# Feed-forward of a post-norm transformer layer: the eight residual additions of each token half move to every second first-layer step

## The chip, the cores and the metric

The program runs on the 8 cores of one Trainium2 chip. Each core takes one sequence of the batch of 8 and runs the same instructions on it; the cores exchange nothing. The metric is the device time of the slowest core in microseconds (us). The engines of a core work from queues of their own and wait for one another by semaphores: PE multiplies matrices (PEld loads its weights), DVE works on vectors, ACT computes functions and scaled copies, SP issues nearly all of the transfers from memory (DMA). POOL does almost nothing here.

## The reference, cut to what matters

```python
# x: 8 sequences x 2048 tokens x 1024
x = layernorm(x + attention(x))            # 8 heads of 256, low-rank keys and values
# feed-forward on the result
h   = x @ W1.T + scale * (x @ m1.T) + b1   # 4096 hidden; m1, m2: outer products of 16 tokens' rows
h   = gelu(h)
out = h @ W2.T + scale * (h @ m2.T) + b2
x   = layernorm(x + out)                   # the "x +" is the residual
```

## The kernel before

The first part (attention and its layer norm) leaves its result in memory as `z1d`, transposed: 1024 features by 2048 tokens. The feed-forward takes the tokens in two halves of 1024 (`tb` = 0, 1). Every float32 operand of a matrix product is split into two parts, A and B, that are multiplied one after the other; ACT writes the A part, DVE the B part.

In one half there are 32 **first-layer steps** (F1; `hc` = 0 to 31), each of which makes 128 hidden rows: PE multiplies 32 times into one of two PSUM tiles (`psHa`, `psHb`; L707). For each step, DVE adds the rank-one term (`add_m1`, L988), ACT takes the gelu (`hf`, L1245) and writes `hA` (L1249), and DVE writes `hB` (L994). Beside it, ACT and DVE split the weights of the step after next (`w1A` L1212, `w1B` L968) out of a staging tile `w1f` with two places, which SP fills (L369).

Four F1 steps make a **group**. Behind each group from the second on come 8 **second-layer tiles** (F2, one for each 128 output features), which multiply the hidden rows of the group before (`psOa`, `psOb`; L725). For each tile, ACT and DVE prepare weights (`w2f` L975, `w2A` L1234, `w2B` L980), and DVE adds the product to the running sum `r2` (L1009). The order is written out by hand in `ffn_order`: F1 0 to 3, F1 4 to 7, F2 of group 0, F1 8 to 11, F2 of group 1, and so on. Every engine goes through this one order in its own queue. On DVE and ACT the third step of a group (`hc % 4 == 2`) also splits one `w2` tile ahead.

The residual is added in eight chunks of 128 features, one by one, through one staging tile `sqf`. The table `RESID` names the step in which each chunk is added. SP issues the load of a chunk at the step before, and from the second chunk on it first waits until the chunk before has been added, since there is only one `sqf`:

```python
# SP, at each F1 step hc
load_w1(k + 2)                     # L369, waits until DVE has split w1 of step k
if hc + 1 in RESID:                # L400, waits v_zr: the chunk before has been added
    load_residual(tb, RESID.index(hc + 1))
# DVE, at each F1 step hc
add_m1(k); split_w1(k + 2); split_h(k)
if hc in RESID:
    add_residual(tb, RESID.index(hc))      # L1015: r2 chunk + sqf
if hc % 4 == 2 and hc > 4:
    split_w2(next_tile(k) + 2)
```

`RESID` also stands in two conditions that decide from which F2 tile on `add_r2` waits for the chunk's addition, and for which partial sum `add_residual` waits. Both are orders within DVE's own queue.

Of the kernel before, what the change touches and what calls it, by code (L numbers as in the profile page):

```python
# [65 lines left out]


ZSTEP = (0, 1, 3, 4, 6, 7, 9, 10)
RESID = (12, 13, 14, 16, 17, 18, 20, 21)


def norm_index(n):
# [10 lines left out]
def build_nc():  # L83
# [183 lines left out]
    def sync_program(e):  # L267
# [97 lines left out]
        def load_w1(n):  # L365
            ge(e, v_w1, n - 1)
            if n >= HCN and n % HCN in (2, 3):
                e.wait_ge(v_zb, DC * (n // HCN + 1))
            e.dma_start(out=w1f[:, (n % 2) * D:(n % 2 + 1) * D], in_=w1p[n % HCN]).then_inc(s_w1[n % 2], 16)  # L369
# [23 lines left out]
        def load_residual(tb, d):  # L393
            if d > 0:
                e.wait_ge(v_zr, DC * tb + d)
            elif tb > 0:
                e.wait_ge(v_ln2, 4 * DC * tb)
            else:
                e.wait_ge(v_w2f, 3)
            e.dma_start(out=sqf[:], in_=z1d[d * 128:(d + 1) * 128, tb * TB:(tb + 1) * TB]).then_inc(s_r2, 16)  # L400
# [23 lines left out]
        for kind, k in ffn_order():  # L424
            tb = k // (HCN if kind == "F1" else NG * DC)
            if kind == "F1":
# [5 lines left out]
                if k + 2 < NTB * HCN:  # L432
                    load_w1(k + 2)
                if hc + 1 in RESID:
                    load_residual(tb, RESID.index(hc + 1))
                if k == 1:
# [297 lines left out]
    def vector_program(e):  # L734
# [242 lines left out]
        def split_w2(m):  # L977
            ws = slice((m % 3) * 512, (m % 3 + 1) * 512)
            e.wait_ge(a_w2, m + 1)
            e.scalar_tensor_tensor(w2B[:, ws], w2f[:, ws], CS, w2A[:, ws],  # L980
                                   op0=ALU.mult, op1=ALU.subtract).then_inc(v_w2)
# [15 lines left out]
        def add_r2(m):  # L997
# [7 lines left out]
            else:  # L1005
                e.wait_ge(v_r2, m - DC + 1)
                if RESID[d] <= 4 * g + 7:
                    e.wait_ge(v_zr, DC * tb + d + 1)
                e.tensor_add(rs, psO[m % 2][:], rs).then_inc(v_r2)  # L1009

        def add_residual(tb, d):
            rs = r2[:, d * TB:(d + 1) * TB]
            e.wait_ge(s_r2, 16 * (DC * tb + d + 1))
            e.wait_ge(v_r2, NG * DC * tb + DC * (RESID[d] // 4 - 1))
            e.tensor_add(rs, rs, sqf[:]).then_inc(v_zr)  # L1015
# [23 lines left out]
        for kind, k in ffn_order():  # L1039
            if kind == "F1":  # L1040
# [7 lines left out]
                if 5 <= k <= 6:  # L1048
                    split_w2(k - 5)
                if hc in RESID:  # L1050
                    add_residual(tb, RESID.index(hc))
                if hc % 4 == 2 and hc > 4:
# [323 lines left out]
```

## Time and profile before

| | us |
|---|---|
| time of three runs | 1925.31, 1931.88, 2032.73; median 1931.88 |
| the profiled execution, its time | 1932.0 |
| its slowest core (core 2), first to last instruction | 1930.5 |
| the other cores | 1900.6 to 1917.8 |
| core 2 busy: PE, DVE, ACT | 1710.4 (89%), 1203.5 (62%), 993.5 (51%) |

All rows below are of core 2 of the profiled execution, if nothing else is said, in us from the first instruction. The feed-forward proper begins at about 825 us. A plain group of it (four F1 steps and eight F2 tiles) takes about 60 us.

### The profile page before, as it was taken

The page shows a single profiled execution, that of the slowest core. Times are in us where ns is not written, and L with a number is a line of the kernel's source. Part 1 is how long each engine was busy: PE and PEld are TensorE (multiplying, and loading weights), DVE is VectorE, ACT ScalarE, POOL GpSimd, SP SyncE. Part 2 cuts the span into 40 slices and gives each one's busy share as a digit, 9 for nine tenths or more (in the row PEclk, how much of TensorE's full clock was granted, in tenths as well). Part 3 has the DMA queues.
Part 4 walks back from the last instruction along what each step waited for, and adds up shares of the span by engine and source line. Part 5 has one row for each costly group of instructions (what it writes and reads, how often), then busy time and mean ns, then how long its engine had stood idle before and what let it go on. Part 6 is the DMA issues. An engine that isn't in the chain of part 4 may idle for free.

```text
span 1930.5 us, 22419 instructions; the slowest of 8 cores (1900.6 to 1930.5 us)
## 1 busy us (share of the span) xinstructions
PE 1710.4 (89%) x6768; PEld 1217.8 (63%) x6768; DVE 1203.5 (62%) x1342; ACT 993.5 (51%) x1469; POOL 2.5 (0%) x7
## 2 busy tenths in 40 slices
PE   6898999988989977099997799999999977999994
PEld 3674555645645644077786687776678766877772
DVE  2666797888887882446545555565665554566454
ACT  1555797688787671236434334455354343345341
POOL 0000000000000000000000000000000000000000
PEclk9998997999997998599998899999999989999997
DMA  7434300003012002532322222233143222222112
GB/s 223 136 89 150 96 12 6 7 9 96 9 24 78 9 17 79 154 104 73 100 85 79 98 85 96 69 119 111 33 159 96 74 90 101 86 88 75 49 39 87
DMA packets 73189, 153.91 MB, mean 80 GB/s; under 512 B 14680, under 2 KB 18792, under 8 KB 73072
## 3 DMA queue, kind: packets, MB, share of 16 engines
q1 hardware_dynamic: 68464, 144.09, 24.5%
q10 hardware_dynamic: 4608, 8.39, 1.2%
q8 instruction: 58, 0.95, 0.2%
q14 instruction: 59, 0.48, 0.1%
HBM read 127.16 MB, written 16.83 MB: 75 GB/s over the span
## 4 chain that ended last, share of the span: by engine, by line
PE 68%; DVE 9%; ACT 8%; issue 7%; DMA 6%; SPq 1%; DVEq 0%; ACTq 0%
PE psOa L725 10%; PE psHa L707 10%; PE psHb L707 9%; PE psOb L725 9%; PE psSb L564 3%; DMA w1f<-w1p 2%; PE psUb L576 2%; PE psUb L577 2%; PE psSa L564 2%; PE psUa L576 2%; PE psUa L577 2%; ACT hf L1245 2%; PE psYa L622 1%; ACT xr L1173 1%; PE psHb L687 1%
## 5 line engine op out<-in xcount | busy, mean ns | idle before, releaser
L905 DVE SCALAR_TENSOR_TENSOR eB<-eA,xr 128x1024 fp32r<-128x1024 f32 x256 | 310.3, 1220 | 38.7 <-ACT eA L1177 22.1
L1212 ACT ACTIVATE w1A<-w1f 128x1024 fp32r<-128x1024 f32 x64 | 67.8, 1059 | 325.0 <-DMA w1f<-w1p 126.1
L725 PE MATMUL psOa<-hA,w2A 128*128 128x512 f32 x512 | 169.6, 414 | 59.0 <-DVE r L1009 55.8
L1173 ACT ACTIVATE xr<-psSa,Ub 128x1024 f32<-128x1024 f32 x128 | 144.1, 1126 | 70.5 <-PE psSa L564 66.3
L1225 ACT ACTIVATE hf<-evb,z1cols 128x128 f32<-128x128 f32 x500 | 158.3, 387 | 20.7 <-DVE hB L994 20.7
L725 PE MATMUL psOa<-hB,w2B 128*128 128x512 f32 x512 | 165.2, 405 | 0.0
L1234 ACT ACTIVATE w2A<-w2f 128x512 fp32r<-128x512 f32 x128 | 80.5, 629 | 158.3 <-PE psOa L725 68.1
L725 PE MATMUL psOb<-hA,w2A 128*128 128x512 f32 x512 | 160.3, 394 | 0.0
L707 PE MATMUL psHb<-zA,w1A 128*128 128x512 f32 x512 | 157.9, 390 | 2.7 <-DVE w1B L968 2.7
L707 PE MATMUL psHa<-zA,w1A 128*128 128x512 f32 x512 | 158.0, 390 | 0.8 <-DVE w1B L968 0.8
L725 PE MATMUL psOb<-hB,w2B 128*128 128x512 f32 x512 | 157.8, 389 | 0.0
L707 PE MATMUL psHa<-zB,w1B 128*128 128x512 f32 x512 | 157.7, 389 | 0.0
L707 PE MATMUL psHb<-zB,w1B 128*128 128x512 f32 x512 | 157.6, 389 | 0.0
L725 PEld LDWEIGHTS psOa<-hA,w2A 128*128 128x128 f32 x512 | 100.5, 199 | 87.7 <-issue 67.2
L1173 ACT ACTIVATE xr<-psSb,Ub 128x1024 f32<-128x1024 f32 x128 | 143.7, 1123 | 13.8 <-PE psSb L564 13.0
L994 DVE SCALAR_TENSOR_TENSOR hB<-hA,hf 128x1024 fp32r<-128x1024 f32 x64 | 78.4, 1225 | 92.9 <-ACT hA L1249 92.9
L968 DVE SCALAR_TENSOR_TENSOR w1B<-w1f,w1A 128x1024 fp32r<-128x1024 f32 x64 | 78.0, 1219 | 60.4 <-ACT w1A L1212 60.4
L725 PEld LDWEIGHTS psOa<-hB,w2B 128*128 128x128 f32 x512 | 101.2, 198 | 22.4
L975 DVE TENSOR_TENSOR w2f<-w2f,hf 128x512 f32<-128x512 f32 x125 | 86.5, 692 | 41.9 <-ACT hf L1225 34.9
L707 PEld LDWEIGHTS psHb<-zA,w1A 128*128 128x128 f32 x512 | 95.9, 188 | 23.7 <-issue 3.9
L725 PEld LDWEIGHTS psOb<-hA,w2A 128*128 128x128 f32 x512 | 96.0, 188 | 23.0 <-issue 3.5
L707 PEld LDWEIGHTS psHa<-zA,w1A 128*128 128x128 f32 x512 | 95.8, 188 | 21.9 <-issue 2.1
(203 smaller groups left out, 3005.0 us busy)
## 6 DMA issues: line engine op xcount, KB each, us to landing
w1f<-w1p SPq DMA_DIRECT2D x64, 512.0 KB, 4.8
w2f<-w2p SPq DMA_DIRECT2D x128, 256.0 KB, 2.7
sqf<-z1d SPq DMA_DIRECT2D x20, 512.0 KB, 4.3
wqs<-wq SPq DMA_DIRECT2D x16, 512.0 KB, 8.1
xf<-xT SPq DMA_DIRECT2D x16, 512.0 KB, 4.8
wos<-woT SPq DMA_DIRECT2D x16, 512.0 KB, 4.5
xqb<-xT SPq DMA_DIRECT2D x32, 256.0 KB, 5.1
z1d<-xqb SPq DMA_DIRECT2D x32, 256.0 KB, 4.2
```

What stands on the lines that cost most here:

```text
L564: mm = e.matmul(psS[u % 2][:, j * 512:(j + 1) * 512], ks[:, kc * 128:(kc + 1) * 128], QS[:, h * T + qi * QBS:h * T + (qi + 1) * QBS], star ...
L576: e.matmul(psU[hq % 2][:], VTA[:, vs], eA[:, es_], start=(kp == 0 and j == 0), stop=False)
L577: mm = e.matmul(psU[hq % 2][:], VTB[:, vs], eB[:, es_], start=False, stop=(kp == 7 and j == 1))
L707: mm = e.matmul(h_bank(k)[:, half * 512:(half + 1) * 512], w[:, ws], halves(z, c, half), start=(c == 0 and w is w1A), stop=(c == DC - 1 an ...
L725: mm = e.matmul(psO[s][:, half * 512:(half + 1) * 512], w[:, ws], halves(hh, slot, half), start=(q == 0 and w is w2A), stop=(q == 3 and w ...
L905: e.scalar_tensor_tensor(eB[:, ss], eA[:, ss], -(CS - 1.0), xr[:, ss], op0=ALU.mult, op1=ALU.add).then_inc(v_eb)
L968: e.scalar_tensor_tensor(w1B[:, ws], w1f[:, ws], CS, w1A[:, ws], op0=ALU.mult, op1=ALU.subtract).then_inc(v_w1)
L975: e.tensor_add(w2f[:, ws], w2f[:, ws], even_tmp(m)).then_inc(v_w2f)
L994: e.scalar_tensor_tensor(hB[:, hs], hA[:, hs], -(CS - 1.0), hf[:], op0=ALU.mult, op1=ALU.add).then_inc(v_h)
L1173: e.activation(out=xr[:, ss], in_=psS[u % 2][:], func=AF.Exp, bias=Ub[:, col:col + 1], scale=1.0).then_inc(a_x)
L1225: op = e.activation(out=even_tmp(m)[:, q * 128:(q + 1) * 128], in_=evb[:, i * 256 + o:i * 256 + o + 128], func=AF.Copy, scale=z1cols[:, b ...
L1234: e.activation(out=w2A[:, ws], in_=w2f[:, ws], func=AF.Copy, scale=CS - 1.0).then_inc(a_w2)
```

## The change

The table of steps is replaced. Nothing else differs.

```diff
-RESID = (12, 13, 14, 16, 17, 18, 20, 21)
+RESID = (12, 14, 16, 18, 20, 22, 24, 26)
```

Chunks 0 to 7 were added at three steps running, three more and two more; now one is added at the first and third step of each of four groups. The instructions of PE, ACT and POOL keep their order. On DVE the additions move (names: `psHa`, `psHb` begin a step, `r` is `r2`). DVE in the first half, from step 12 on, before:

```order
L988 SCALAR_TENSOR_TENSOR psHa<-ubc,z1cols,psHa 128x1024
L968 SCALAR_TENSOR_TENSOR w1B<-w1f,w1A 128x1024
L994 SCALAR_TENSOR_TENSOR hB<-hA,hf 128x1024
L1015 TENSOR_TENSOR r<-r,sqf 128x1024
L988 SCALAR_TENSOR_TENSOR psHb<-ubc,z1cols,psHb 128x1024
L968 SCALAR_TENSOR_TENSOR w1B<-w1f,w1A 128x1024
L994 SCALAR_TENSOR_TENSOR hB<-hA,hf 128x1024
L1015 TENSOR_TENSOR r<-r,sqf 128x1024
L988 SCALAR_TENSOR_TENSOR psHa<-ubc,z1cols,psHa 128x1024
```

DVE at the same place in the changed kernel:

```order
L988 SCALAR_TENSOR_TENSOR psHa<-ubc,z1cols,psHa 128x1024
L968 SCALAR_TENSOR_TENSOR w1B<-w1f,w1A 128x1024
L994 SCALAR_TENSOR_TENSOR hB<-hA,hf 128x1024
L1015 TENSOR_TENSOR r<-r,sqf 128x1024
L988 SCALAR_TENSOR_TENSOR psHb<-ubc,z1cols,psHb 128x1024
L968 SCALAR_TENSOR_TENSOR w1B<-w1f,w1A 128x1024
L994 SCALAR_TENSOR_TENSOR hB<-hA,hf 128x1024
L988 SCALAR_TENSOR_TENSOR psHa<-ubc,z1cols,psHa 128x1024
L968 SCALAR_TENSOR_TENSOR w1B<-w1f,w1A 128x1024
L994 SCALAR_TENSOR_TENSOR hB<-hA,hf 128x1024
L1015 TENSOR_TENSOR r<-r,sqf 128x1024
L980 SCALAR_TENSOR_TENSOR w2B<-w2f,w2A 128x512
```

Step 13 has lost its addition, and step 14 adds the second chunk instead of the third, still ahead of the `w2B` split. SP's queue at the steps 12 to 15 of the same half and the F2 tiles behind them, before (`w1f` and `w2f` are weights, `sqf` a residual chunk):

```order
L369 DMA w1f<-w1p 128x1024
L400 DMA sqf<-z1d 128x1024
L369 DMA w1f<-w1p 128x1024
L400 DMA sqf<-z1d 128x1024
L369 DMA w1f<-w1p 128x1024 x2
L400 DMA sqf<-z1d 128x1024
L375 DMA w2f<-w2p 128x512 x8
```

The same place of SP's queue in the changed kernel:

```order
L369 DMA w1f<-w1p 128x1024 x2
L400 DMA sqf<-z1d 128x1024
L369 DMA w1f<-w1p 128x1024 x2
L400 DMA sqf<-z1d 128x1024
L375 DMA w2f<-w2p 128x512 x8
```

Before, the `w1f` loads for steps 15 and 16 each stood directly behind a residual load. Now the loads for steps 14 and 15 go together ahead of the residual load, and the one for step 16 stands behind it; the second residual load of the group stands behind the load for step 17.

## Rows read from the trace of the kernel before

**Rows 1.** Busy times by stage: core 2's attention part, then groups by their first hc.

```profile
core 2: us, PE busy (x) PEld busy (x) DVE busy (x) ACT busy (x) POOL busy (x), PEclk, DMA share, GB/s
0.00:850.00 850.00, 718.15 (x2602) 429.96 (x2603) 593.81 (x681) 529.49 (x590) 2.50 (x7) 0.92 0.25 72
918.82:978.65 59.83, 58.30 (x257) 47.97 (x257) 34.47 (x36) 27.37 (x52) 0.00 (x0) 1.00 0.32 100
978.65:1051.08 72.43, 61.27 (x257) 49.87 (x257) 37.86 (x39) 27.01 (x52) 0.00 (x0) 0.91 0.26 80
1051.08:1122.82 71.74, 61.25 (x258) 49.83 (x257) 37.65 (x39) 27.02 (x52) 0.00 (x0) 0.93 0.29 96
1122.82:1185.54 62.72, 60.10 (x258) 49.04 (x257) 36.36 (x38) 27.15 (x52) 0.00 (x0) 0.97 0.23 73
1185.54:1245.38 59.84, 58.31 (x258) 47.98 (x257) 34.19 (x36) 27.38 (x52) 0.00 (x0) 1.00 0.32 99
...
1522.35:1594.45 72.10, 60.61 (x258) 49.46 (x257) 37.92 (x39) 27.01 (x52) 0.00 (x0) 0.91 0.25 81
1594.45:1665.63 71.18, 61.21 (x258) 49.80 (x257) 37.66 (x39) 27.02 (x52) 0.00 (x0) 0.93 0.29 97
1665.63:1728.35 62.72, 60.06 (x257) 48.98 (x257) 36.37 (x38) 27.15 (x52) 0.00 (x0) 0.97 0.24 76
```

**Rows 2.** Waits by engine and releaser, from 650 us on: us in total, times, longest.

```profile
ACT w1A L1212 <- DMA w1f<-w1p: 126.1, 13, 19.6
...
PE psOa L725 <- DVE r L1009: 55.8, 14, 11.5
```

**Rows 3.** Waits of the DMA queue SP, whole span.

```profile
SPq L395 <- DVE r L1015: 194.4, 14, 18.1
```

**Rows 4.** The chain that ended last (start us, us, what), around step 12, both halves.

```profile
978.65 7.27 PE psHa L707 x32
...
991.16 1.23 DVE r L1015
992.45 0.33 SPq L400
...
992.86 5.97 DMA w1f<-w1p
...
1547.61 7.71 DMA w1f<-w1p
```

**Rows 5.** PE in order of time: second-layer tiles that waited [idle before].

```profile
956.61 0.70 PE L725 MATMUL psOa<-hA,w2A 128*128 128x512 f32 x2 [1.53 <-DVE r L1009]
...
1026.36 1.19 PE L725 MATMUL psOa<-hA,w2A 128*128 128x512 f32 x2 [9.95 <-DVE r L1009]
```

**Rows 6.** PE's 16 matmuls after the second of these waits: busy, granted clock.

```profile
1026.36:1032.95 6.59, 6.59 (x17) 0.56 0.29 80
```

**Rows 7.** DVE in order of time: step 10's end, a second-layer fold, step 12's end.

```profile
945.77 0.68 DVE L980 SCALAR_TENSOR_TENSOR w2B<-w2f,w2A 128x512 fp32r<-128x512 f32 x1
948.01 1.29 DVE L988 SCALAR_TENSOR_TENSOR psHb<-ubc,z1cols,psHb 128x1024 f32<-128x1024 f32 x1 [1.56 <-PE psHb L707]
...
957.38 0.69 DVE L975 TENSOR_TENSOR w2f<-w2f,hf 128x512 f32<-128x512 f32 x1 [0.32 <-ACT hf L1225]
...
993.34 1.29 DVE L988 SCALAR_TENSOR_TENSOR psHb<-ubc,z1cols,psHb 128x1024 f32<-128x1024 f32 x1 [0.97 <-PE psHb L707]
```

**Rows 8.** Landing times of the w1f loads, by line (L369).

```profile
DMA to landing us min/median/max: 3.3/4.8/9.4
```

**Rows 9.** Landing times of the residual loads, by line (L400).

```profile
DMA to landing us min/median/max: 3.8/4.3/6.1
```

**Rows 10.** Page, DMA issues: KB each, median us to landing.

```profile
w2f<-w2p SPq DMA_DIRECT2D x128, 256.0 KB, 2.7
```

**Rows 11.** Span and mean granted clock of two cores.

```profile
core 2: 1930.5 us, clock 0.944
...
core 4: 1917.8 us, clock 0.951
```

**Rows 12.** PE's waits on core 4, from 860 us on.

```profile
PE psOa L725 <- DVE r L1009: 54.5, 14, 10.3
```

## The prediction

> **What bounds the kernel now.** I read the stages first: busy times over one group after another [rows 1]. In a plain group, as F1 8 to 11, PE is busy 58.30 of 59.83 us at a granted clock of 1.00. The groups that hold the old residual steps are longer: 72.43, 71.74 and 62.72 us in the first half, 72.10, 71.18 and 62.72 in the second, with the same number of matmuls. So the question is where six groups lose 2.9 to 12.6 us each.
>
> Second, the waits [rows 2]. PE waits 55.8 us in 14 places for DVE's addition into r (L1009), the longest 11.5 us. In a plain group this wait is 1.53 us, in F1 12 to 15 it is 9.95 [rows 5], and the 16 matmuls of the tile behind the long one run at a granted clock of 0.56 and take 6.59 us [rows 6]; in a plain group 16 take 58.30 / 16 = 3.64, since four steps of 32 and eight tiles of 16 make 256. PE is thus the last to wait. What makes DVE late is in the same view: ACT waits 126.1 us in 13 places for the w1f transfer.
>
> Third, the chain [rows 4] tells why that transfer is late, and the waits of SP's queue confirm it [rows 3]. Step 12 ends on PE at 978.65 + 7.27 = 985.92. DVE adds residual chunk 0 at 991.16 to 992.39; only then may SP issue the next residual load (992.45), and the w1f load queued behind it goes out at 992.86, landing at 998.83. In the kernel before, that is the load for step 15, which ACT splits at the start of step 13's work, at 985.92 + 7.27 = 993.19 if the data are there. ACT is 5.6 us late, its gelu behind the split with it, and DVE behind both. The same follows at step 13, and the last late step hands the delay to the F2 tile on which PE waits. SP was held by this in 14 places, 194.4 us in all: seven loads in each half wait for the chunk before.
>
> **The change part by part.**
>
> *What is removed.* No two steps in a row add a residual. SP now issues the loads for steps 14 and 15 ahead of the residual load that waits for step 12's addition. Their own conditions (DVE has split the weights of steps 12 and 13, which it does in the work of steps 10 and 11) are met before step 12 begins. So no w1f load is late for step 13, and the chain above is cut. The value is the excess of the six groups over 59.83 us: 12.60 + 11.91 + 2.89 + 12.27 + 11.35 + 2.89 = 53.91 us [rows 1]. This holds both the long waits and the slow matmuls behind them.
>
> *What is left of the hold.* SP still waits for the addition of the group's first residual step, now with the load for the fourth step after it (16 behind step 12) in its queue. Released as before, 0.47 us after the addition ends, it goes out at 992.86 and lands after 5.97 us as in rows 4, at 998.83. ACT wants it when step 14 leaves PE: 978.65 + 3 × 7.27 = 1000.46. It is 1.6 us early: cost 0. This happens four times in a half, eight in all. Bounds: eight such pieces of the chain, each behind a residual load, took 4.68 to 7.71 us, and 7.71 gives 0.1 us late [rows 4]; the slowest w1f load anywhere took 9.4 [rows 8], 1.8 us late. At 1.8 in all eight places, all of it passed on to PE, the cost is 14.4 us. I take 0, since the typical pieces lie near 5.7. A gain below 0 is excluded: an earlier landing isn't used.
>
> *The other loads behind the hold.* The second residual load of a group waits for the addition at the third step, which ends two steps after 992.4, at 1006.9. Behind it on SP are the w2f loads of the F2 tiles. The first fold that needs one, at 957.38 in a plain group [rows 7], falls at 957.38 + 59.83 = 1017.2; the load goes out at about 1007.4 and takes 2.7 [rows 10], so 7 us remain: 0. The residual load itself has two steps of 7.27, against a landing of 4.3, at most 6.1 [rows 9]: 0.
>
> *What moves on DVE.* The eight additions of 1.22 us stay. At the first step of a group the gap before the next step's work is still 0.97 us with the addition in it (at 993.34 in [rows 7]). At the third step the addition stands ahead of a w2B split. Step 10 has the split without the addition, and 1.56 us of idle time follow it [rows 7]; the addition takes 1.15 us of queue (hB to addition to the next instruction), so 0.4 us remain: cost 0. If this cover were gone, each us too much would reach the wait at the F2 tile in the third-step groups. The groups F1 24 to 27 had no residual and get two additions; the group F1 20 to 23, the cheapest that holds a residual now, costs 2.89 us more than a plain one [rows 1], which is the upper bound for each of the eight new groups, 23.1 in all. I take 0, because those 2.89 come with two neighbouring steps and these aren't.
>
> *Whether the slowest core gains it.* Core 2 is the slowest by 12.7 us [rows 11], and core 4, the next, has nearly the same waits (54.5 against 55.8) [rows 12]. If core 2 gains 53.9 it comes to 1876.6; core 4, with a gain as small as 41, would come to the same. So core 2 decides, or nearly.
>
> *Sum.* The profiled execution took 1932.0 us, span 1930.5 and 1.5 around it. 1932.0 - 53.9 = 1878.1. The median of the runs, 1931.88, is the same within 0.1 us, so no correction: 1878 us, 2.8% less. About 2% is what this measurement can tell from no change; the bound is 1893.2 below and 1970.5 above.
>
> **A rule that speaks against it.** By these rows PE holds a clock of 1.00 through whole groups in which it waits 1.53 us [rows 1], so filling the gaps of the other groups should leave it there. The Trainium skill, in "TensorE: Matmul & The Clock Gate", Part 1, warns of a peak-current limiter that takes a whole die to 13/16 of the clock when its cores run dense matmuls together. By that figure the feed-forward after the change, some 875 us, would take 875 × 16/13 = 1077 and the kernel about 2080 us, an estimate from the page. The plain groups at 1.00, with all eight cores in the same program, don't show it. It is the last rival below.
>
> **The rivals.**
>
> *The second addition of a group does not fit.* DVE has 0.4 us to spare at steps 14, 18, 22 and 26, and ACT 1.6 us at the load. If either slips, each of the eight groups ends like F1 20 to 23 does now: 8 × 2.89 = 23.1 us given back, 1901 us (1.6% less). For it: the margins are small. Against: both come out positive with the durations of the trace.
>
> *The change doesn't do what it says.* The six groups would be long for the additions themselves, not for the held loads; those stay, and the time is 1932. For it: eight additions are eight, wherever they are. Against: F1 20 to 23 holds two of the eight and loses 2.9 us, F1 12 to 15 holds three and loses 12.6; an addition of 1.22 us can't do that.
>
> *The clock falls when PE has no long pauses.* Place: the feed-forward groups and second-layer tiles from 918.8 to 1848 us, 929 us, 875 after the gain. At a mean clock c they take 875/c. The gain is gone at c = 875/929 = 0.942; at 0.92, the clock of the attention part [rows 1], they take 951, and the kernel 1878 + 76 = 1954, slower than before. For it: the clock is below 1 in parts of this kernel. Against: it falls behind pauses (0.56 after 9.95 us) and is 1.00 in the groups without them.
>
> **How the numbers follow.** Forecast 0.84: the mechanism is read off directly in the chain, with its price in whole groups. The slip 0.09, no effect 0.03, the clock 0.04, half of that beyond 2% (below a clock of about 0.905). Faster by over 2% is the forecast alone: 0.84. Within 2%: 0.09 + 0.03 + 0.02 = 0.14. Slower: 0.02. The range: below, the lowest run 1925.31 - 53.9 = 1871.4, and a little for waits of PE on w1B that go with the late loads: 1870. Above, the forecast with the 14.4 us of late loads: 1892. It leaves out the three rivals, 0.16.
>
> **What would show it.** In the changed kernel's stages, the groups from F1 12 to F1 27 should be 59.8 to 60.5 us each, with a clock of 1.00. PE's wait for L1009 should fall from 55.8 to about 14 × 1.53 = 21 us, none above 2.5; ACT's wait for w1f in the feed-forward steps should nearly vanish; SP should still wait for L1015 in 14 places, without harm. The prediction is wrong if the groups stay at 62 us or more (then look whether ACT waits for w1f at the third steps, or DVE goes from the w2B split to the next step without a gap), or if the groups are even but the clock is below 1.00.

## The result, and the profile after

The changed kernel takes 1876.13 us (median of 4 runs), the kernel before 1928.6 (median of 4). The ratio is 0.9735, 95% interval 0.9688 to 0.9782: 2.7% less, beyond the 2% that counts as clear here. Executions in which the cores of one die or both show a lower mean clock occur with the kernel before and with changed ones alike (2032.73 and 1937.75 us here); the medians hold them, the ratios leave them out. The ratio here compares 1921.17, 1925.31 and 1931.88 us (mean 1926.1) with 1872.98, 1875.53 and 1876.74 (mean 1875.1): 51.0 us less.

The profiled execution took 1876.7 us; its slowest core is again core 2, with 1875.2 us. Its stages, group by group as in [rows 1] (first-layer steps from 8, 12, 16, 20 and 24, then from 8 in the second token half):

```profile
core 2: us, PE busy (x) PEld busy (x) DVE busy (x) ACT busy (x) POOL busy (x), PEclk, DMA share, GB/s
914.88:974.73 59.85, 58.32 (x257) 47.98 (x257) 34.47 (x36) 27.38 (x52) 0.00 (x0) 1.00 0.33 107
974.73:1034.57 59.84, 58.31 (x257) 47.98 (x257) 36.68 (x38) 27.39 (x52) 0.00 (x0) 1.00 0.27 79
1034.57:1094.40 59.83, 58.31 (x257) 47.97 (x257) 36.72 (x38) 27.37 (x52) 0.00 (x0) 1.00 0.36 117
1094.40:1154.24 59.84, 58.31 (x257) 47.97 (x257) 36.51 (x38) 27.38 (x52) 0.00 (x0) 1.00 0.26 79
1154.24:1214.07 59.83, 58.30 (x257) 47.97 (x257) 36.46 (x38) 27.38 (x52) 0.00 (x0) 1.00 0.32 106
1433.55:1493.35 59.80, 58.27 (x257) 47.96 (x256) 34.55 (x36) 27.39 (x52) 0.00 (x0) 1.00 0.32 106
```

All groups are plain now. The four with two additions each (DVE busy 36.5 to 36.7 us instead of 34.5) are as long as those with none, and the granted clock is 1.00 in all of them. The four of the second half took 239.33 us together, from 1471.51 to 1710.84, also at 1.00. The waits of PE, as in [rows 2]:

```profile
PE psOa L725 <- DVE r L1009: 21.7, 14, 3.0
PE psOa L725 <- DVE r L1004: 3.1, 2, 1.6
```

From 55.8 us to 21.7, again in 14 places. Of ACT's 13 waits for a `w1f` load in [rows 2], three lie at the start of the feed-forward and stay; the ten in the six long groups are gone. What ACT waits for ahead of the split, from 860 us on, is PE:

```profile
ACT w1A L1212 <- PE psHb L707: 121.4, 27, 9.2
ACT w1A L1212 <- PE psHa L707: 118.6, 27, 9.1
```

SP's own wait is not gone:

```profile
SPq L395 <- DVE r L1015: 200.0, 14, 17.6
```

SP is held as often as before and a little longer (194.4 us in [rows 3]). What changed is what stands behind it. SP's queue in order of time, from step 12 to the second-layer tiles:

```profile
988.52 0.33 SPq L400 DMA_DIRECT2D sqf<-z1d  x1
988.94 3.29 SPq L369 DMA_DIRECT2D w1f<-w1p  x2
1002.98 0.33 SPq L400 DMA_DIRECT2D sqf<-z1d  x1
1003.39 0.86 SPq L375 DMA_DIRECT2D w2f<-w2p  x2
```

The two loads from 988.94 on are those for steps 16 and 17. ACT splits the first of them in the work of step 14 and takes it up in time, waiting for PE and not for a transfer:

```profile
996.58 1.06 ACT L1212 ACTIVATE w1A<-w1f 128x1024 fp32r<-128x1024 f32 x1 [3.40 <-PE psHa L707]
```

DVE at the third step of the group, where the addition stands ahead of the `w2B` split:

```profile
1001.69 1.22 DVE L1015 TENSOR_TENSOR r<-r,sqf 128x1024 f32<-128x1024 f32 x1
1002.82 0.69 DVE L980 SCALAR_TENSOR_TENSOR w2B<-w2f,w2A 128x512 fp32r<-128x512 f32 x1
1003.93 1.29 DVE L988 SCALAR_TENSOR_TENSOR psHb<-ubc,z1cols,psHb 128x1024 f32<-128x1024 f32 x1 [0.42 <-PE psHb L707]
```

Of the 1.56 us of idle time at this place in [rows 7], 0.42 remain, as worked out.

### The profile page after: what moved, and what is told of

Its sections match the earlier page's. It is cut to its first block, busy times and chain, and to the rows that moved or that the text cites. A ratio compares the mean times of both kernels' runs of the same rounds, so it can differ in the third digit from the quotient of the medians.

```text
span 1875.2 us, 22409 instructions; the slowest of 8 cores (1857.3 to 1875.2 us)
## 1 busy us (share of the span) xinstructions
PE 1691.6 (90%) x6768; PEld 1207.0 (64%) x6768; DVE 1203.3 (64%) x1342; ACT 994.9 (53%) x1469; POOL 2.5 (0%) x7
## 4 chain that ended last, share of the span: by engine, by line
PE 73%; DVE 9%; ACT 7%; issue 6%; DMA 3%; SPq 1%; DVEq 0%; ACTq 0%
PE psHa L707 12%; PE psHb L707 12%; PE psOa L725 9%; PE psOb L725 9%; PE psSb L564 3%; PE psUb L576 2%; PE psUb L577 2%; PE psSa L564 2%; PE psUa L576 2%; PE psUa L577 2%; PE psYa L622 1%; PE psHb L687 1%; PE psYb L626 1%; PE psHa L685 1%; ACT xr L1173 1%
## 5 line engine op out<-in xcount | busy, mean ns | idle before, releaser
L1212 ACT ACTIVATE w1A<-w1f 128x1024 fp32r<-128x1024 f32 x64 | 67.8, 1060 | 296.7 <-PE psHb L707 124.9
L725 PE MATMUL psOa<-hA,w2A 128*128 128x512 f32 x512 | 161.8, 397 | 24.9 <-DVE r L1009 21.7
L725 PE MATMUL psOa<-hB,w2B 128*128 128x512 f32 x512 | 158.9, 392 | 0.0
L707 PE MATMUL psHb<-zA,w1A 128*128 128x512 f32 x512 | 157.8, 389 | 0.2 <-issue 0.2
L725 PEld LDWEIGHTS psOa<-hA,w2A 128*128 128x128 f32 x512 | 95.5, 189 | 52.1 <-issue 33.1
L975 DVE TENSOR_TENSOR w2f<-w2f,hf 128x512 f32<-128x512 f32 x125 | 86.5, 692 | 45.5 <-ACT hf L1225 36.7
L725 PEld LDWEIGHTS psOa<-hB,w2B 128*128 128x128 f32 x512 | 96.7, 189 | 20.5
L903 DVE TENSOR_SCALAR eA<-xr 128x1024 fp32r<-128x1024 f32 x134 | 92.6, 691 | 26.5 <-ACT xr L1173 21.9
```

What stands on the lines that cost most here:

```text
L707: mm = e.matmul(h_bank(k)[:, half * 512:(half + 1) * 512], w[:, ws], halves(z, c, half), start=(c == 0 and w is w1A), stop=(c == DC - 1 an ...
L725: mm = e.matmul(psO[s][:, half * 512:(half + 1) * 512], w[:, ws], halves(hh, slot, half), start=(q == 0 and w is w2A), stop=(q == 3 and w ...
L903: e.tensor_scalar_mul(eA[:, ss], xr[:, ss], 1.0 / CS).then_inc(v_ea)
L975: e.tensor_add(w2f[:, ws], w2f[:, ws], even_tmp(m)).then_inc(v_w2f)
```

## The experiments

Two causes fit a gain from spreading the additions: the `w1f` load that waits on SP behind a residual load (the theory), or the work of additions in neighbouring steps on DVE (the rival). The first two runs hold one of them fixed and change the other.

**Old steps, later load.** The table is the one of before. SP issues each residual load in the step of its addition, behind that step's `w1f` load, instead of one step ahead.

```diff
 RESID = (12, 13, 14, 16, 17, 18, 20, 21)
-                if hc + 1 in RESID:
-                    load_residual(tb, RESID.index(hc + 1))
+                if hc in RESID:
+                    load_residual(tb, RESID.index(hc))
```

> The old table (12, 13, 14, 16, 17, 18, 20, 21), but SP issues each residual load one step later, behind the w1f load of the step in which the chunk is added, so that no w1f load for the next step waits for an addition. Theory of the held load: the chunk for step 13 goes out at the end of step 12's addition, lands 4.3 us later, before DVE reaches the addition of step 13; all six long groups become plain, PE's waits for L1009 are 1.5 us each, and the time is that of the changed kernel, 1872 to 1884 us. Rival, that additions in neighbouring steps are too much work for DVE: the table is the old one, so the time stays at 1925 to 1932.

Measured: 1875.39 us against 1926.21; ratio 0.975, interval 0.9731 to 0.977. That is the whole gain, with the old table. PE's waits for the sum on the slowest core, and SP's queue there from step 12 on:

```profile
PE psOa L725 <- DVE r L1009: 22.5, 14, 2.1
```


```profile
983.32 0.33 SPq L400 DMA_DIRECT2D sqf<-z1d  x1
983.74 0.38 SPq L369 DMA_DIRECT2D w1f<-w1p  x1
990.51 0.33 SPq L400 DMA_DIRECT2D sqf<-z1d  x1
```

And DVE there, in order of time: three additions at three steps running, and then the next step:

```profile
982.03 1.22 DVE L1015 TENSOR_TENSOR r<-r,sqf 128x1024 f32<-128x1024 f32 x1
...
989.23 1.22 DVE L1015 TENSOR_TENSOR r<-r,sqf 128x1024 f32<-128x1024 f32 x1
...
996.48 1.22 DVE L1015 TENSOR_TENSOR r<-r,sqf 128x1024 f32<-128x1024 f32 x1
...
998.72 1.29 DVE L988 SCALAR_TENSOR_TENSOR psHb<-ubc,z1cols,psHb 128x1024 f32<-128x1024 f32 x1 [0.43 <-PE psHb L707]
```

The residual load for step 13 goes out at 983.32, right behind the first addition, and the second addition starts on time, 7.2 us behind the first; the third is also on time. The rival falls: three neighbouring additions cost nothing if no `w1f` load for the next step waits behind a residual load. A `w1f` load still goes out right behind a residual load (983.74), but it is the one for step 16, wanted a step later than the load that stood there before. So two transfers side by side are not what costs the time either.

**New steps, earlier load.** The table is the new one; SP issues the residual load two steps ahead, so that the `w1f` load for the next step again stands behind it.

```diff
 RESID = (12, 14, 16, 18, 20, 22, 24, 26)
-                if hc + 1 in RESID:
-                    load_residual(tb, RESID.index(hc + 1))
+                if hc + 2 in RESID:
+                    load_residual(tb, RESID.index(hc + 2))
```

> The new table (12, 14, ... 26), but SP issues each residual load one step earlier than the changed kernel does, two steps ahead of the addition, so that the w1f load for the next step stands behind it again. Theory of the held load: in the groups from step 12, 16 and 20 a w1f load is late for the second step by about 5.6 us and for the fourth by about 10, PE's wait at the tile behind them is about 11 us as in the kernel before, some 12.4 us more than a plain group with the slow matmuls behind it; six such groups and two with one late load (2.9) make 80 us: 1945 to 1965 us, slower than the kernel before. Rival, that the spacing of the additions on DVE is what counts: the spacing is the new one, so the time stays at 1872 to 1880.

Measured: a ratio of 1.0028 to the kernel before, interval 0.9988 to 1.0069; the runs that are compared took 1930.6 to 1933.0 us. The whole gain is gone with the new table in place, so the spacing on DVE does not make it. The size was expected too high, 1945 to 1965. ACT on the slowest core at steps 13 and 15, and the tile for which PE waits, show why:

```profile
992.70 1.06 ACT L1212 ACTIVATE w1A<-w1f 128x1024 fp32r<-128x1024 f32 x1 [8.10 <-DMA w1f<-w1p]
...
1009.39 1.06 ACT L1212 ACTIVATE w1A<-w1f 128x1024 fp32r<-128x1024 f32 x1 [7.90 <-DMA w1f<-w1p]
```

```profile
1017.48 1.19 PE L725 MATMUL psOa<-hA,w2A 128*128 128x512 f32 x2 [7.38 <-DVE r L1009]
```

Step 12 leaves PE at about 980.7 on this core, so step 13 leaves it at 987.9 and step 15 at 1002.4. The first load is 4.8 us late, the second 7.0, not 5.6 and 10: without an addition in step 13, DVE catches up more between them than I had counted. PE waits 7.4 us instead of 11. In each half, from PE's wait behind step 11 to its wait behind step 31 (951.32 to 1276.88, 1498.94 to 1826.25), the core took 325.56 and 327.31 us for five groups; plain groups would have taken 5 × 59.83 = 299.15. The excess is 54.6 us; added to the changed kernel's 1876.1 it makes 1930.7.

**Short additions.** The kernel before, with the work of the additions taken away and the loads and waits left: it leaves the residual out of all but 8 of the 1024 columns of each chunk.

```diff
-            rs = r2[:, d * TB:(d + 1) * TB]
+            rs = r2[:, d * TB:d * TB + 8]
...
-            e.tensor_add(rs, rs, sqf[:]).then_inc(v_zr)
+            e.tensor_add(rs, rs, sqf[:, 0:8]).then_inc(v_zr)
```

> The kernel before, but each residual addition covers only 8 of the chunk's 1024 columns (the residual is left out for the others), so that DVE's additions cost next to nothing while all loads and waits stay. Theory of the held load: each release comes 1.15 us earlier, so a group with three residual steps loses about 9 us instead of 12, the group from step 20 nearly none: 4 x 9 = 36 of the 54 us stay, 1905 to 1920 us. Rival, additions too much work for DVE: without them the groups are plain, 1872 to 1884.

Measured: ratio 0.9921, interval 0.9897 to 0.9945; the two runs that are compared took 1907.8 and 1909.3 us. Some 15 us of the 51 come back, as expected of earlier releases; the rest stays, and the rival (1872 to 1884) falls. PE's waits on the slowest core, behind the groups from step 12 and from step 20:

```profile
1015.50 1.19 PE L725 MATMUL psOa<-hA,w2A 128*128 128x512 f32 x2 [6.30 <-DVE r L1009]
...
1145.80 0.70 PE L725 MATMUL psOa<-hA,w2A 128*128 128x512 f32 x2 [1.53 <-DVE r L1009]
```

With hardly any work in the additions, PE still waits 6.30 us behind a group with three residual steps; behind the group with two it waits as in a plain one.

**Odd steps.** Additions at the second and fourth step of a group.

```diff
-RESID = (12, 14, 16, 18, 20, 22, 24, 26)
+RESID = (13, 15, 17, 19, 21, 23, 25, 27)
```

> The new table moved by one step (13, 15, ... 27): additions at the second and fourth step of each group, the fourth on the way to the tile for which PE waits. Theory: the w1f loads behind the residual loads are those for steps 17, 21, 25 and 29, wanted two steps after the release; DVE has 1.53 us of idle time between hB of the fourth step and the first fold, and the addition takes 1.15; so the same time as the changed kernel, 1872 to 1882, with PE's waits for L1009 at 1.5 us. Rival, that the changed kernel owes its time to the particular steps (first and third) and that an addition at the fourth step delays the tile: each of eight groups ends 1.2 us later or more, with a slower clock up to 2.9, 1886 to 1900.

Measured: 1874.8 us, ratio 0.9762, interval 0.9702 to 0.9822. PE's wait for L1009 on the slowest core, as in [rows 2]:

```profile
PE psOa L725 <- DVE r L1009: 19.3, 14, 1.5
```

Odd steps do as well as even ones; the addition of the fourth step fits into the 1.53 us in which DVE waits for ACT.

**Third-step load made late.** How far does the margin at the `w1f` load that still is held reach? The loads for steps 16, 20, 24 and 28 wait for DVE's `hB` of the group's second step.

```diff
             ge(e, v_w1, n - 1)
+            if n % 4 == 0 and n % HCN >= 16:
+                e.wait_ge(v_h, n - 2)
```

> The changed kernel, with the w1f load for the fifth step after the group's first (the loads for steps 16, 20, 24 and 28) held back until DVE has written hB of the group's second step, so that it goes out about 5.6 us later than the addition releases it, lands some 2.8 us after step 14 (18, 22, 26) has left PE, and everything else stays. Theory: the prediction's margin of 1.6 us at this load and 0.4 on DVE is real; beyond it the delay reaches the tile for which PE waits: waits of 3.5 instead of 1.5 us in eight places and slower matmuls behind them, 4 to 5 us each: 1900 to 1915 us. Rival, that a late load at the third step is worked off in the fourth: 1872 to 1882.

Measured: 1888.25 to 1890.71 us, ratio 0.982, interval 0.9799 to 0.9841; the changed kernel's 0.9688 to 0.9782 doesn't reach it. ACT and then PE on the slowest core (two lines were added, so L1214 and L1011 are L1212 and L1009 of before):

```profile
998.39 1.06 ACT L1214 ACTIVATE w1A<-w1f 128x1024 fp32r<-128x1024 f32 x1 [5.46 <-DMA w1f<-w1p]
```

```profile
1013.23 0.70 PE L727 MATMUL psOa<-hA,w2A 128*128 128x512 f32 x2 [2.50 <-DVE r L1011]
...
1073.97 1.12 PE L727 MATMUL psOa<-hA,w2A 128*128 128x512 f32 x2 [2.46 <-DVE r L1011]
```

Plain, ACT's split starts 0.1 us after PE's step, at 996.3; it is 2.1 us late. Of these, ACT's idle time between split and gelu (0.47 us) and DVE's 0.42 us are cover; about 1.0 us reaches PE, whose eight waits are 2.4 to 2.8 us long instead of 1.53, 8.4 us more in all. Behind five of them the first pair of matmuls takes 1.0 to 1.2 us instead of 0.70 and the whole tile 5.4 to 6.7 instead of 3.9, another 9 us by the clock (granted 0.68 behind the wait at 1073.97, 1.00 behind the one at 1013.23). That covers the some 15 us by which the compared runs are longer than the changed kernel's. The rival, that such a delay is worked off in one step, falls: only half of it is. The load landed earlier than expected (2.1 us late, not 2.8), and not every wait slowed the clock, so the cost was some 15 us, not 24 to 39.

**Sum before fold.** With the held loads out of the way, PE's waits of 1.53 us, one at the end of each of twelve groups, are what is left in the groups. Here DVE adds the first three tiles of each block to the running sum ahead of the fold for which it waits on ACT.

```diff
+                if k % DC < 3:
+                    add_r2(k)
                 if k + 3 < NTB * NG * DC:
                     fold_w2(k + 3)
-                add_r2(k)
+                if k % DC >= 3:
+                    add_r2(k)
```

> The changed kernel, and in the first three F2 tiles of each block DVE adds the tile to the running sum ahead of folding the next w2 tile instead of behind it. In the changed kernel PE still waits 1.53 us at the third tile of each of 14 blocks: hB ends, DVE idles 1.53 us for ACT's part of the fold, folds, and only then adds. Theory: with the sum first it starts right behind hB, 2.2 us earlier, and PE's 14 waits for L1009 and two of 1.6 for L1004 go: 24 us less, 1848 to 1858 us. Rival, that the folds, 1 to 2 us later, make the w2 splits late and the wait only moves to the fourth to sixth tile: 1866 to 1880.

Measured: 1854.79 us (1852.0 to 1856.09, 5 runs); ratio to the kernel before 0.9639, interval 0.9621 to 0.9656. This is the fastest version, with the one below, and beats both kernels. PE's waits for the sum on the slowest core:

```profile
PE psOb L725 <- DVE r L1009: 3.7, 4, 2.7
```

From 21.7 us in 14 places to 3.7 in 4. The busy times of core 0 of this kernel over a stretch of the middle groups bear on the clock:

```profile
1000.00:1060.00 60.00, 59.98 (x265) 49.42 (x264) 38.08 (x40) 28.52 (x56) 0.00 (x0) 1.00 0.32 99
```

**Sum first, and the next half's loads later.** The same mechanism at another place: behind step 31, SP's loads of the next token half wait for DVE's `zB` splits, and `w2f` loads stand behind them. All but the first two are issued one tile later, behind the next `w2f` load; the edit is to the kernel of the run above.

```diff
-                if tb + 1 < NTB and j in ZSTEP:
-                    c = ZSTEP.index(j)
-                    if c == 0:
-                        load_z(tb + 1, 0)
-                        load_z(tb + 1, 1)
+                if tb + 1 < NTB and j == 0:
+                    load_z(tb + 1, 0)
+                    load_z(tb + 1, 1)
+                if tb + 1 < NTB and j - 1 in ZSTEP:
+                    c = ZSTEP.index(j - 1)
                     if c + 2 < DC:
                         load_z(tb + 1, c + 2)
```

> The same as the one with the sum before the fold, and the loads for the next token half, which wait on SP for DVE's zB splits, are each issued behind the w2f load of the tile after, instead of ahead of it. It is the change's mechanism at another place: in the changed kernel DVE waits for late w2f loads there, 0.9 to 3.8 us at a time, and PE waits 0.4, 0.4 and 3.0 us with slower matmuls behind. Theory: these go as well, 3 to 6 us less than without this edit, 1843 to 1854 us. Rival, the w2f loads are late because the 512 KB loads take up the transfer engines, not because they stand behind a wait: no difference, 1848 to 1858.

Measured: ratio 0.9635, interval 0.9616 to 0.9654, the same as without the edit. The waits changed, though. In the kernel above, on its slowest core, DVE waits for `w2f` loads from 860 us on:

```profile
DVE w2f L975 <- DMA w2f<-w2p: 6.9, 5, 2.1
```

With this edit there is no such wait in the view, on any of the eight cores (3.5 to 6.9 us each in the kernel above), and PE's wait for the sum on the slowest core is this:

```profile
PE psOb L725 <- DVE r L1009: 1.4, 3, 0.7
```

The same loads still go out, so the late `w2f` loads came from their place in the queue; but the time that they cost, some 2 us of PE's waits between these two profiles, is too small for the runs to show. Whether it is gained stays open.

## Why the prediction was right

**The place of the loss.** The six long groups, as the sum has it: their excess of 53.91 us is gone, and all groups are 59.8 us.

**The cause.** The held `w1f` load, read off in the chain [rows 4], was shown from both sides: the old table, with the hold moved to a load that is wanted a step later, gives the whole gain; the new table, with the hold on the next step's load, gives none. The rival "the change doesn't do what it says" falls with the first of these.

**The remaining hold at zero cost.** Right: SP waits 200.0 us in 14 places, and in the groups no `w1f` load is late. The margin was tried: 2.1 us past it, about 1 us reaches each of eight tiles.

**The slip of the second addition.** It did not happen; 0.42 us were left where 0.4 had been worked out.

**The clock.** It stays at 1.00 in the fuller groups; in the second half, on all eight cores, in each of the five stretches of 59.8 us from 1493.35 to 1792.5. In the run with the sum first PE was busy 59.98 of 60.00 us at 1.00. So the fuller groups did not bring on, in these profiled executions, the limiter of which the Trainium skill warns in "TensorE: Matmul & The Clock Gate", Part 1.

**How close the sum came is partly luck.** 1876.1 lies 2 us below the forecast of 1878, inside the range. But the sum starts from 1932.0 us, 5.9 above the mean of the compared executions of the kernel before (1926.1), and takes off 53.9 where they differ by 51.0; a start that is too high and a gain 2.9 too large cancel in part, and the forecast lies 3 us above the mean of the compared executions after. In the profiled executions the spans of the eight cores fell by 32 to 61 us, 47 on average. Core 2, the slowest in both, fell by 55.3 us, and not by the six groups alone; in the main these are:

- 55.5 in the stretches from the wait behind step 11 to the one behind step 27 (956.61 to 1223.34 and 1498.72 to 1766.14 before, 952.68 to 1192.03 and 1471.51 to 1710.84 after). That is 1.6 more than the six groups: before, PE's wait at 1498.72 was 1.88 us and the matmuls behind it ran at a granted clock of 0.51 from 1499.72 to 1503.08; after, the wait there is 1.53 and the clock 1.00. Why that wait was longer is not shown.
- 3.9 ahead of the first wait of the feed-forward, where nothing was changed (896.77 and 892.85). That point differs from core to core: 873 to 897 before, 877 to 893 after.
- 4.5 lost at the end of the first half (1283.17 to 1438.53, now 1251.86 to 1411.68). This stretch took 154.6 to 157.8 us on the eight cores before (mean 155.7) and 155.1 to 159.8 after (mean 156.8). The ranges overlap, so most of the 4.5 is a difference between cores and executions; whether the change adds the 1.1 us was not tried.

**A sign that failed.** PE's waits for the sum were to be 14 of about 1.53 us, none above 2.5. Twelve are; the other two stand in that last stretch, one of 0.4 and one of 3.0 (at 1285.48), the latter behind a `w2f` load for which DVE waited 3.8 us. A wait of this kind stood there before too (2.38 us on core 4).

## What to carry to other kernels

A queue that issues transfers in order is held by the first one that has to wait, so look at what stands behind a waiting load, not at the wait: 14 waits of SP (194.4 and 200.0 us in all) cost some 51 us in one order and nothing in another. A cure that leaves the compute alone is to issue a load that waits for compute behind the loads that don't; moving the compute (as the change does) worked just as well here, and only because it moves the load with it. Count the margin from the release to the moment at which the load behind is wanted, and count what the engines in between can work off.

## What the runs showed that was not expected

A delay was worked off faster here than I had counted. In the run with the earlier load, step 13's split was 4.8 us late and the second late load was released only 1.8 us later than in a plain group: DVE's addition of step 14 ended at 1003.4, where a plain group would have it at 980.7 + 14.5 + 6.4 = 1001.6. DVE began `hB` of step 14 at 1001.07, 5.0 us behind that of step 13 (996.07), where PE's pace is 7.25: 2.3 us won back in one step that found its inputs ready. Pauses of PE of 1.53 us left its clock at 1.00 in all groups of the changed kernel; with pauses of 2.4 to 2.8 us (the run with the late third-step load) the matmuls behind were slow in some places and not in others, and so they were behind the pause of 1.88 us in the kernel before (a granted clock of 0.51 on core 2; on core 4 none of the matmuls behind the same pause were slow).
